# Eight cores, cross attention and a factored layer: x ahead of the second part of Wk, other warm-up products

## The chip, the cores and the metric

The kernel runs on the eight cores of one Trainium2 chip, with 4 of the 32 batches on each; every core runs the same program on its own data. The metric is the device time in microseconds, which ends with the slowest of the eight cores.

## What is computed

x and ctx are 32 x 64 x 512, a batch with 64 channels and 512 positions. Everything is f32.

```python
def xattn(q, k, v, Wq, Wk, Wv, Wo, bo, g):           # 8 heads of 64
    qh, kh, vh = Wq @ q, Wk @ k, Wv @ v               # 64 channels -> 512, per batch
    qh = softmax(qh, over the 64 of a head) / 8
    kh = softmax(kh, over the 512 positions)
    context = kh @ vh.T                               # per head, 64 x 64
    out = Wo @ (context.T @ qh) + bo
    return out / max(norm over channels, 1e-12) * g * 8

x = x + xattn(layernorm(x), ctx, ctx, ...)
W = U_top*relu(S_top*alpha+beta) @ Vh_top + U_tail*S_tail @ Vh_tail + U_r*S_r*relu(D) @ R @ V_r
x = x + layernorm(x) @ W.T + bias                     # 512 -> 512
```

## The kernel before

Two batches of 64 channels fill the 128 partitions: a pair, and there are two pairs per core. The keys' side makes 16 blocks: k_logit (L407) multiplies one 128-column part of Wk by the raw context of a pair, one product of 64 rows for each of its two batches, into two banks ps_kl; VectorE takes the negative maximum of each (k_maximum, L751), ScalarE the exponent (k_exponent, L625), TensorE turns the result (k_turn, L419), and ScalarE copies it out. The queries' side starts with the layer norm of x: VectorE x_stats (L734), x_moments, x_variance, GpSimd x_rstd (L343), VectorE x_normal (L746), and then q_logit (L456), which multiplies the normalised x by Wq. Maxima, exponents, sums, reciprocals, a scaling on GpSimd and a turn follow for 16 blocks. Then come the attention's output products (o_all, o_part), the norm, the weight matrix of the second layer out of its factors (w_product) and its application (ffn_all, ffn_half).

Each engine works through a list of steps that is written out by hand (TENSOR_ORDER L58, SCALAR_ORDER, VECTOR_ORDER L82, POOL_ORDER) and waits on semaphores. TensorE's list begins warm_up0, k_logit0, warm_up1, k_turn0, k_logit1, k_turn1, q_logit0; VectorE's begins k_maximum0, k_maximum1, x_stats0, x_moments0, x_variance0, x_normal0; ScalarE's begins k_exponent0, k_exponent1, k_copy0.

All loads are issued by SyncE (L315 to L330) on one queue, one after the other: the context of pair 0, Wk in two parts (WK_PARTS L131: its first 128 columns, then the other 384), x of pair 0, Wq, and the rest. k_logit0 waits for the context and for Wk's first part, k_logit1 for the second part; x_stats0 waits for x.

The warm-ups are products whose result nobody reads (warm_up, L610): eight ahead of k_logit0 and four behind it (WARM_UPS L104). Their operand is the first quarter of U_hi, of type fp32r, which VectorE fills with zeros (L956) before it does anything else; TensorE and ScalarE wait for that (semaphore warm_ok). ScalarE's first activation (L725) only loads its table. An f32 product stands in the trace as two records of half the work each, an fp32r product as one.

Of the kernel before, what the change touches and what calls it, by code (L numbers as in the profile page):

```python
# [8 lines left out]
ACT = mybir.ActivationFunctionType  # L9
AX = mybir.AxisListType  # L10
F32 = mybir.dt.float32
F32R = mybir.dt.float32r

P = 128
# [86 lines left out]
    q_norm10 v_low1 q_norm11 v_low2 v_low3 norm_pow0 q_norm12 residual0 g_bias1 q_norm13 q_norm14 q_norm15 x1_low0  # L101
    norm_pow1 x1_rstd0 norm_pow2 norm_pow3 x1_rstd1
""")
WARM_UPS = 8, 4  # L104

SHIFTED = 4

# [17 lines left out]
def half(h):  # L125
    return slice(h * N // 2, (h + 1) * N // 2)
# [3 lines left out]
FIRST_C, FIRST_WK, FIRST_X, FIRST_WQ = range(4)  # L130
# [12 lines left out]
def xattn_ffn(nc, first, second, vo_w, ctx_t, cols, r4, bias, v_t, u_t, x_t, out):  # L143
    es = ExitStack()
    with es:
        def sb(name, shape, dt=F32):
            return es.enter_context(nc.sbuf_tensor(name, shape, dt))

        def sem(name):
            return es.enter_context(nc.semaphore(name))  # L150
# [6 lines left out]
        ps_kt = es.enter_context(nc.psum_tensor("ps_kt", [P, 2, BANK], F32))  # L157
# [8 lines left out]
        scratch = sb("scratch", [P, 1])  # L166
# [23 lines left out]
        U_hi = sb("U_hi", [P, R_TILES, N], F32R)  # L190
# [6 lines left out]
        x_pair = sb("x_pair", [P, PAIRS, N])  # L197
# [44 lines left out]
        x_landed = [sem(f"x_landed{p}") for p in range(PAIRS)]  # L242
# [7 lines left out]
        v_hi_ok, u_hi_ok, u_lo_ok = sem("v_hi_ok"), sem("u_hi_ok"), sem("u_lo_ok")  # L250
        v_mean_ok, v_cen_ok, vr_mean_ok = sem("v_mean_ok"), sem("v_cen_ok"), sem("vr_mean_ok")
        v_lo_ok = [sem(f"v_lo_ok{r}") for r in range(R_TILES)]
        core_ok, bm_ok, rank_ok, warm_ok = sem("core_ok"), sem("bm_ok"), sem("rank_ok"), sem("warm_ok")

        x_st, x_mv, x_var, x_rs = sem("x_st"), sem("x_mv"), sem("x_var"), sem("x_rs")
        x_nrm_ok = sem("x_nrm_ok")
# [57 lines left out]
        @block.sync  # L314
        def _(sp):  # L315
            sp.dma_start(c_in[:, 0, :], first[:, FIRST_C, :]).then_inc(c_landed[0], 16)
            for i, at in enumerate(WK_PARTS):
                sp.dma_start(wk_sb[:, at], first[:, FIRST_WK, at]).then_inc(wk_in[i], 16)
            sp.dma_start(x_pair[:, 0, :], first[:, FIRST_X, :]).then_inc(x_landed[0], 16)
            sp.dma_start(wq_sb[:], first[:, FIRST_WQ, :]).then_inc(wq_in, 16)  # L320
            sp.dma_start(vo_sb[:], vo_w).then_inc(vo_in, 16)
            sp.dma_start(cols_sb[:], cols).then_inc(cols_in, 16)
            sp.dma_start(ctxT[:], ctx_t).then_inc(ctxT_in, 16)
            sp.dma_start(c_in[:, 1, :], second[:, 0, :]).then_inc(c_landed[1], 16)
            sp.dma_start(x_pair[:, 1, :], second[:, 1, :]).then_inc(x_landed[1], 16)
            sp.dma_start(r4_sb[:], r4).then_inc(r4_in, 16)
            sp.dma_start(v_sb[:], v_t).then_inc(v_in, 16)
            sp.dma_start(u_sb[:], u_t).then_inc(u_in, 16)
            sp.dma_start(bias_bc[:], bias.to_broadcast([P, N])).then_inc(bc_in, 16)
            sp.dma_start(xT[:], x_t).then_inc(xT_in, 16)  # L330
            sp.wait_ge(y_ok[0], 1)
            sp.dma_start(out[0], y[0][:]).then_inc(y_out, 16)
            for h in range(2):
                sp.wait_ge(y_ok[1], h + 1)
                sp.dma_start(out[1, :, half(h)], y[1][:, half(h)]).then_inc(y_out, 16)
            sp.wait_ge(y_out, 16 * 3)

        @block.gpsimd
        def _(pool):
# [29 lines left out]
            def residual(_):  # L369
                pool.wait_ge(xT_in, 16)  # L370
                pool.wait_ge(os_ok, 1)
                pool.tensor_tensor(x1T[0][:], o_g[0][:], xT[:, 0, :], ALU.add).then_inc(x1_ok[0], 1)
                last[0] = (x1_ok[0], 1)

            def x1_low(_):
                pool.wait_ge(x1_hi_ok[0], 1)
                pool.tensor_tensor(x1T_lo[0][:], x1T[0][:], x1T_hi[0][:], ALU.subtract).then_inc(x1_lo_ok[0], 1)
                last[0] = (x1_lo_ok[0], 1)
# [27 lines left out]
        def _(pe):  # L406
# [105 lines left out]
            def o_part(n):  # L512

                _, at, js = tail_part(n)
                wait(pe, q_sb, 2 * CHUNKS + 2 * (js[-1] + 1))
                if n == 1:
                    pe.wait_ge(g_sb, 2)
                elif n == 2:
                    pe.wait_ge(st_ok[0], 1)
                    pe.wait_ge(x1b_ok[0], 1)  # L520
                for t in range(TILES):
                    last = o_product(1, t, o_bank[n][:, out_at(n)], span(js))
                last.then_inc(o_mm[1], 1)
# [85 lines left out]

            def warm_up(n):  # L610

                pe.wait_ge(warm_ok, 1)
                for i in range(WARM_UPS[n]):
                    pe.matmul(ps_kt[:, 0, :], U_hi[:, 0, 0:P], U_hi[:, 0, :], start=True, stop=True)  # L614

            steps = {"k_logit": k_logit, "k_turn": k_turn, "m_product": m_product, "g_product": g_product,
                     "q_logit": q_logit, "q_shift": q_shift, "q_turn": q_turn, "o_all": o_all, "o_part": o_part,
# [7 lines left out]
        def _(act):  # L625
# [95 lines left out]
                act.wait_ge(m_mm, PAIRS)  # L721
                act.activation(W_hi[:, i, :], w_bank[i % 2][:], ACT.Copy).then_inc(w_hi_ok[i], 1)

            act.wait_ge(warm_ok, 1)
            act.activation(scratch[:], U_hi[:, 0, 0:1].bitcast(F32), ACT.Exp)  # L725
            steps = {"vo_scale": vo_scale, "k_exponent": k_exponent, "k_copy": k_copy, "m_copy": m_copy, "q_exponent": q_exponent,
                     "q_copy": q_copy, "v_sum": v_sum, "v_centre": v_centre, "v_high": v_high, "rank_sum": rank_sum, "rank_right": rank_right, "u_high": u_high, "o_copy": o_copy, "o_square": o_square,
                     "x1_high": x1_high, "w_high": w_high}
# [4 lines left out]
        def _(dve):  # L733
# [219 lines left out]
                dve.scalar_tensor_tensor(out=y[p][:, cols], in0=ps[:, cols], scalar=rstd2[:, p:p + 1],  # L953
                                         in1=x1b[p][:, cols], op0=ALU.mult, op1=ALU.add).then_inc(y_ok[p], 1)

            dve.memset(U_hi[:, 0, :].bitcast(F32), 0.0).then_inc(warm_ok, 1)  # L956
            dve.wait_ge(ident_ok, 1)
            dve.tensor_copy(ident_r[:], ident[:]).then_inc(ident_ok, 1)
            steps = {"x_stats": x_stats, "x_moments": x_moments,
# [11 lines left out]
def build():  # L971
    nc = bass.Bass("TRN2", target_bir_lowering=False)

    def arg(name, shape):
        return nc.dram_tensor(name, shape, F32, kind="ExternalInput").ap()

    out = nc.dram_tensor("out", [PAIRS, P, N], F32, kind="ExternalOutput").ap()
    xattn_ffn(nc, arg("first", [P, 4, N]), arg("second", [P, 2, N]), arg("vo_w", [P, TILES, 2, C]),
              arg("ctx_t", [P, BATCH, CHUNKS, C]), arg("cols", [P, COLS]), arg("r4", [R_ROWS, R4_COLS]),
              arg("bias", [1, N]), arg("v_t", [P, R_TILES, N]), arg("u_t", [P, R_TILES, N]),  # L980
              arg("x_t", [P, PAIRS, N]), out)
    return nc
# [49 lines left out]
```

## Time and profile before

| | us |
|---|---|
| median of 3 runs | 88.29 (88.25 to 90.18) |
| the profiled execution, whole | 88.03 |
| its longest core span (core 6) | 86.5 |
| the spans of all cores | 85.1 to 86.5 |
| TensorE busy on core 6 | 76.9 |
| VectorE, ScalarE, GpSimd busy | 68.8, 56.6, 35.2 |

A span runs from the first to the last instruction of a core; the whole time has the start and the end of the launch around it. TensorE's busy time has pipelined products in it, so it is not time at the engine's peak. Times in rows are counted from the start of the core's span.

### The profile page before, as it was taken

Reading aid. Unit: us, or ns where it says so; the run is one execution under the profiler, and the core shown is the slowest. Engines: PE = TensorE matmul, PEld = TensorE weight load, DVE = VectorE, ACT = ScalarE, POOL = GpSimd, SP = SyncE. Lnnn points to the kernel's source line nnn. Section 1 sums busy time; section 2 is a strip of 40 time slices with the busy share of each in tenths; the row PEclk is TensorE's granted clock in tenths of the full one; section 3 lists DMA queues with packets and bytes.
Section 4 is the critical chain, followed back from the end, with each engine's and each line's share of the span. In section 5 each row is a group of like instructions: output and inputs, shape, how many; then the busy total and the mean of one; then the engine's idle time right before and its main releaser. Section 6 shows DMA issues by size and latency. Waiting matters only on the chain.

```text
span 86.5 us, 2027 instructions; the slowest of 8 cores (85.1 to 86.5 us)
## 1 busy us (share of the span) xinstructions
PE 76.9 (89%) x565; PEld 46.3 (54%) x565; DVE 68.8 (80%) x153; ACT 56.6 (65%) x126; POOL 35.2 (41%) x40
## 2 busy tenths in 40 slices
PE   1989579788989999999999999977999999999870
PEld 1743337243535264548434535736887768777660
DVE  3204676699899989999999999999599968468970
ACT  1501847699999999999999999990205755533100
POOL 5200020045091404540904690990849668427020
DMA  0679999999510000000000000000000000000023
GB/s 7 139 67 234 384 320 311 227 330 326 224 42 0 0 0 0 8 0 0 0 0 0 8 4 4 4 0 0 0 0 0 8 0 0 0 0 0 31 99 124
DMA packets 2531, 6.27 MB, mean 72 GB/s; under 512 B 276, under 2 KB 916, under 8 KB 2264
## 3 DMA queue, kind: packets, MB, share of 16 engines
q1 hardware_dynamic: 2520, 6.13, 24.4%
q8 instruction: 5, 0.08, 0.4%
q14 instruction: 6, 0.05, 0.2%
HBM read 5.61 MB, written 0.52 MB: 71 GB/s over the span
## 4 chain that ended last, share of the span: by engine, by line
PE 59%; DVE 12%; issue 9%; DMA 8%; ACT 4%; POOL 2%; SPq 1%; DVEq 1%; ACTq 0%; POOLq 0%
PE ps_kl L559 12%; DMA x_pair<-first 8%; PE ps_q L469 7%; PE ps_mo L499 6%; PE ps_kl L416 6%; PE ps_qt L489 5%; PE ps_kt L427 5%; PE ps_mo L441 4%; DVE U_lo L817 3%; PE ps_q L567 3%; PE ps_kt L493 2%; ACT VO L646 2%; DVE sum_q L773 1%; ACT ek L630 1%; PE ps_qt L499 1%
## 5 line engine op out<-in xcount | busy, mean ns | idle before, releaser
L352 POOL TENSOR_TENSOR qn<-eq,rec_q 128x512 f32<-128x512 f32 x16 | 16.6, 1042 | 23.1 <-DVE rec_q L777 20.7
L630 ACT ACTIVATE ek<-ps_kl,neg_max_k 128x512 f32<-128x512 f32 x16 | 10.9, 689 | 5.6 <-DVE neg_max_k L753 5.6
L753 DVE TENSOR_REDUCE neg_max_k<-ps_kl 128x1 f32<-128x512 f32 x16 | 10.3, 679 | 4.9 <-PE ps_kl L416 4.9
L773 DVE TENSOR_REDUCE sum_q<-eq 128x8 f32<-128x512 f32 x16 | 10.7, 678 | 1.9 <-ACT eq L658 1.6
L636 ACT ACTIVATE ekT<-ps_kt 128x512 f32<-128x512 f32 x16 | 9.6, 602 | 2.0 <-PE ps_kt L427 1.9
L427 PEld LDWEIGHTS ps_kt<-ident,ek 64*128 64x128 f32 x128 | 5.8, 138 | 8.3 <-issue 8.3
L416 PE MATMUL ps_kl<-c_in,wk_sb 64*128 64x512 f32 x32 | 9.5, 668 | 0.8 <-ACT ek L630 0.6
L661 ACT ACTIVATE eq<-eq 128x512 f32<-128x512 f32 x12 | 7.3, 633 | 4.0 <-DVE eq L768 4.0
L469 PE MATMUL ps_q<-wq_sb,x_nrm 64*128 64x512 f32 x32 | 8.8, 624 | 1.1 <-DVE x_nrm L748 0.6
L427 PE MATMUL ps_kt<-ident,ek 64*128 64x64 f32 x128 | 7.2, 230 | 1.5 <-ACT ek L630 0.7
L762 DVE TENSOR_REDUCE neg_max_f<-ps_q 128x8 f32<-128x512 f32 x12 | 7.8, 672 | 0.0
L768 DVE TENSOR_TENSOR eq<-ps_q,neg_max_f 128x512 f32<-128x512 f32 x12 | 7.8, 680 | 0.0
L559 PE MATMUL ps_kl<-U_hi,V_hi 128*128 128x512 f32 x16 | 6.7, 420 | 1.0 <-DVE U_lo L817 1.0
L441 PE MATMUL ps_mo<-ekT,ctxT 128*64 128x512 f32 x32 | 7.5, 601 | 0.0
L358 POOL TENSOR_TENSOR V_lo<-v_sb,V_hi 128x512 fp32r<-128x512 f32 x4 | 5.5, 1392 | 3.4 <-ACT V_hi L686 3.4
L614 PE MATMUL ps_kt<-U_hi 128*128 128x512 f32 x12 | 4.9, 570 | 1.9 <-DVE U_hi L956 1.9
L559 PE MATMUL ps_kl<-U_lo,V_hi 128*128 128x512 f32 x16 | 6.3, 392 | 0.0
L559 PE MATMUL ps_kl<-U_hi,V_lo 128*128 128x512 f32 x16 | 6.2, 390 | 0.0
L670 ACT ACTIVATE qT<-ps_kt 128x512 f32<-128x512 f32 x7 | 4.1, 591 | 2.9 <-PE ps_kt L493 2.9
L489 PEld LDWEIGHTS ps_qt<-ident,qn 128*128 128x128 f32 x36 | 3.8, 140 | 4.2 <-issue 4.0
L489 PE MATMUL ps_qt<-ident,qn 128*128 128x128 f32 x36 | 5.9, 286 | 0.1
L365 POOL TENSOR_TENSOR rnorm<-ssq_c,minus_half 128x2 f32<-128x2 f32 (+2 forms) x4 | 4.3, 1088 | 3.8 <-DVE ssq_c L884 3.8
(142 smaller groups left out, 156.2 us busy)
## 6 DMA issues: line engine op xcount, KB each, us to landing
v_sb<-v_t SPq DMA_DIRECT2D x1, 1024.0 KB, 14.3
u_sb<-u_t SPq DMA_DIRECT2D x1, 1024.0 KB, 16.3
ctxT<-ctx_t SPq DMA_DIRECT2D x1, 512.0 KB, 8.3
xT<-x_t SPq DMA_DIRECT2D x1, 512.0 KB, 17.3
r_sb<-r SPq DMA_DIRECT2D x1, 290.6 KB
c_in<-first SPq DMA_DIRECT2D x1, 256.0 KB, 3.8
x_pair<-first SPq DMA_DIRECT2D x1, 256.0 KB, 6.9
wq_sb<-first SPq DMA_DIRECT2D x1, 256.0 KB, 7.0
```

Of the source, the lines that this page charges most:

```text
L352: pool.tensor_tensor(qn[v % 2][:], eq[v % 3][:], rec_q[:, v, :].unsqueeze(2).to_broadcast([P, HEADS, DH]), ALU.mult).then_inc(q_norm, 1)
L416: last = pe.matmul(ps_kl[b][:], wk_sb[rows_of(b), at], c_in[rows_of(b), p, :], start=True, stop=True)
L427: last = pe.transpose(ps_kt[:, h, j * C:(j + 1) * C], ek[k % 4][r, j * P:(j + 1) * P], ident[r, r])
L441: last = pe.matmul(ps_mo[b * C:(b + 1) * C, :], ctxT[:, 2 * p + b, j, :], ekT[2 * p + b][:, j, :], start=(j == 0), stop=(j == CHUNKS - 1))
L469: last = pe.matmul(ps_q[b][:], x_nrm[rows_of(b), p, at], wq_sb[rows_of(b), :], start=True, stop=True)
L489: last = pe.transpose(ps_qt[:, t * P:(t + 1) * P], qn[v % 2][:, 2 * t:2 * t + 2, :], ident[:])
L559: pe.matmul(ps[:], a[:, r, i * P:(i + 1) * P], b[:, r, :], start=(r == 0 and a is V_hi and b is U_hi), stop=False)
L630: act.activation(ek[k % 4][:], ps_kl[k % 2][:], ACT.Exp, bias=neg_max_k[:, k:k + 1], accum_out=sum_k[:, b // 2, t, b % 2:b % 2 + 1]).then_ ...
L636: act.activation(ekT[b][:, :, t * P:(t + 1) * P].rearrange("p j (h i) -> p j h i", h=2), ps_kt[:, :, 0:BANK // 2].rearrange("p h (j i) -> ...
L753: dve.tensor_reduce(neg_max_k[:, k:k + 1], ps_kl[k % 2][:], AX.X, ALU.max, negate=True).then_inc(k_max, 1)
L762: dve.tensor_reduce(maxima[:], heads(ps_q[v % 2][:]), AX.X, ALU.max, negate=True).then_inc(q_max, 1)
L773: dve.tensor_reduce(sum_q[:, v, :], eq[v % 3][:], AX.X, ALU.add).then_inc(q_sum, 1)
```

## The change

Three things. SyncE sends x of pair 0 between Wk's two parts, no longer behind the second. The warm-ups are 6 and 2 in number; both operands are now a constant 1.0 of type f32, one column that is always there (written ahead of the program's first barrier) and is read 128 and 256 times over, and a product has 256 columns in place of 512. VectorE's filling of U_hi and the semaphore warm_ok go; ScalarE's first activation reads the same constant.

```diff
-WARM_UPS = 8, 4
+WARM_UPS = 6, 2
...
             for i, at in enumerate(WK_PARTS):
                 sp.dma_start(wk_sb[:, at], first[:, FIRST_WK, at]).then_inc(wk_in[i], 16)
-            sp.dma_start(x_pair[:, 0, :], first[:, FIRST_X, :]).then_inc(x_landed[0], 16)
+                if i == 0:
+                    sp.dma_start(x_pair[:, 0, :], first[:, FIRST_X, :]).then_inc(x_landed[0], 16)
...
             def warm_up(n):
 
-                pe.wait_ge(warm_ok, 1)
+                one = nc.const_aps.tensor(1.0, (P, 1), F32)
                 for i in range(WARM_UPS[n]):
-                    pe.matmul(ps_kt[:, 0, :], U_hi[:, 0, 0:P], U_hi[:, 0, :], start=True, stop=True)
+                    pe.matmul(ps_kt[:, 0, 0:2 * P], one.to_broadcast([P, P]), one.to_broadcast([P, 2 * P]), start=True, stop=True)
...
-            act.wait_ge(warm_ok, 1)
-            act.activation(scratch[:], U_hi[:, 0, 0:1].bitcast(F32), ACT.Exp)
+            act.activation(scratch[:], nc.const_aps.tensor(1.0, (P, 1), F32), ACT.Exp)
...
-            dve.memset(U_hi[:, 0, :].bitcast(F32), 0.0).then_inc(warm_ok, 1)
             dve.wait_ge(ident_ok, 1)
```

## Rows read from the trace of the kernel before

**Rows 1.** The cores: span and granted clock of five of the eight.
```profile
core 0: 86.2 us, clock 1.000
core 1: 85.1 us, clock 1.000
...
core 4: 86.4 us, clock 0.997
core 5: 86.3 us, clock 1.000
core 6: 86.5 us, clock 1.000
```

**Rows 2.** The chain that ended last, core 6: start, length, what.
```profile
2.44 6.85 DMA x_pair<-first
...
9.38 0.71 DVE st L736
...
12.15 1.13 PE ps_q L469 x4
```

**Rows 3.** Timeline of core 6: start, length, instruction, [idle before <-releaser].
```profile
0.52 0.10 POOL L972 MEMSET const-float32-1.0<- 128x1 f32 x1
...
1.07 0.38 SPq L316 DMA_DIRECT2D c_in<-first  x1
...
1.24 0.48 DVE L956 MEMSET U_hi<- 128x512 f32 x1 [1.24 <-PEq L972]
...
1.88 3.75 PE L614 MATMUL ps_kt<-U_hi 128*128 128x512 f32 x8 [1.88 <-DVE U_hi L956]
...
5.90 1.64 PE L416 MATMUL ps_kl<-c_in,wk_sb 64*128 64x512 f32 x4 [0.27 <-DMA wk_sb<-first]
...
7.46 1.19 PE L614 MATMUL ps_kt<-U_hi 128*128 128x512 f32 x4
7.64 1.29 DVE L753 TENSOR_REDUCE neg_max_k<-ps_kl 128x1 f32<-128x512 f32 x2 [4.90 <-PE ps_kl L416]
...
9.35 0.46 PE L427 MATMUL ps_kt<-ident,ek 64*128 64x64 f32 x8 [0.70 <-ACT ek L630]
9.38 0.69 DVE L736 BATCH_NORM_STATS2 st<-x_pair 128x6 f32<-128x512 f32 x1 [0.46 <-DMA x_pair<-first]
...
10.16 1.13 PE L416 MATMUL ps_kl<-c_in,wk_sb 64*128 64x512 f32 x4 [0.35 <-ACT ek L630]
```

**Rows 4.** The same chain later on: products of 512 columns, f32 and fp32r.
```profile
28.44 1.87 PE ps_mo L441 x8
...
60.76 2.73 PE ps_kl L559 x12
```

**Rows 5.** Timelines of cores 0, 1, 4 and 5: k_logit0 and x_stats0 of each.
```profile
6.66 1.13 PE L416 MATMUL ps_kl<-c_in,wk_sb 64*128 64x512 f32 x4 [1.09 <-DMA wk_sb<-first]
...
9.10 0.68 DVE L736 BATCH_NORM_STATS2 st<-x_pair 128x6 f32<-128x512 f32 x1
...
5.56 1.13 PE L416 MATMUL ps_kl<-c_in,wk_sb 64*128 64x512 f32 x4
...
8.01 0.68 DVE L736 BATCH_NORM_STATS2 st<-x_pair 128x6 f32<-128x512 f32 x1
...
5.88 1.84 PE L416 MATMUL ps_kl<-c_in,wk_sb 64*128 64x512 f32 x4 [0.26 <-DMA wk_sb<-first]
...
9.04 0.68 DVE L736 BATCH_NORM_STATS2 st<-x_pair 128x6 f32<-128x512 f32 x1
...
5.74 2.08 PE L416 MATMUL ps_kl<-c_in,wk_sb 64*128 64x512 f32 x4
...
9.14 0.68 DVE L736 BATCH_NORM_STATS2 st<-x_pair 128x6 f32<-128x512 f32 x1
```

**Rows 6.** DMA issues, size and us to landing: Wk's second part (core 6), x (core 1).
```profile
wk_sb<-first SPq DMA_DIRECT2D x1, 192.0 KB, 6.6
...
x_pair<-first SPq DMA_DIRECT2D x1, 256.0 KB, 4.4
```

More of the change, by code:

```diff
@@ L252, in xattn_ffn @@
         v_lo_ok = [sem(f"v_lo_ok{r}") for r in range(R_TILES)]
-        core_ok, bm_ok, rank_ok, warm_ok = sem("core_ok"), sem("bm_ok"), sem("rank_ok"), sem("warm_ok")
+        core_ok, bm_ok, rank_ok = sem("core_ok"), sem("bm_ok"), sem("rank_ok")
         x_st, x_mv, x_var, x_rs = sem("x_st"), sem("x_mv"), sem("x_var"), sem("x_rs")
```

## The prediction

> **What bounds the kernel now.** The cores are read first: eight spans between 85.1 and 86.5 us [rows 1]. The program ends with its slowest core, so an edit counts only by what it does to the latest of eight. The profiled execution took 88.03 us, that is 1.53 us outside the longest span (core 6, 86.5); the runs shown have their median at 88.29, 0.26 above it.
>
> Next comes the chain that ended last on core 6 [rows 2]. It opens with 6.85 us of waiting for x_pair (sent at 2.44, landed at 9.29), goes through the statistics (9.38), POOL's power and x_nrm to the first query product at 12.15. From there TensorE hardly stops. So the start of x_stats0 sets the end: from it to the end of the span core 6 takes 86.5 - 9.38 = 77.1 us, core 0 86.2 - 9.10 = 77.1, core 1 85.1 - 8.01 = 77.1, core 5 77.2 and core 4 77.3 or 77.4 [rows 1, 3, 5]. What moves x_stats0 by t moves that core's end by t, give or take 0.2.
>
> But x_stats0 stands third on DVE, behind k_maximum0 and 1, 1.29 us together, which wait for both halves of k_logit0 [rows 3]. On core 6 they ended at 8.93 and DVE then idled 0.46 for x. On cores 0, 1, 4 and 5 the row of x_stats0 shows no idle at all before it [rows 5]: there x had landed, and k_logit0 decides. From the end of k_logit0 to x_stats0 they need 1.31 to 1.32 (core 0: 6.66 + 1.13 = 7.79, then 9.10; core 1: 6.69, 8.01; core 4: 7.72, 9.04; core 5: 7.82, 9.14).
>
> **k_logit0 before.** The eight warm-ups start at 1.88, 0.16 after DVE's memset ended, and take 3.75 [rows 3]. The last ended streaming about 5.5, and k_logit0 follows at 5.56 on core 1, or when Wk's first part lands (5.90 on core 6, 6.66 on core 0). Its length differs: 1.13 on cores 0 and 1, 1.84 on core 4, 2.08 on core 5 [rows 5]. I read this as TensorE's clock. The rows grant 1.00 everywhere, from before the first product on, and do not resolve the beginning, but a warm-up takes 3.75/8 = 0.47 where twelve products of the same shape take 2.73 later, 0.23 each [rows 4]: the lower level, 1.2 GHz, against 2.4. Core 5 ran k_logit0 all at the lower level. For a product that starts there and is overtaken by the rise, length = 1.13 + 0.457 x (time until the rise), since 1 - 1.13/2.08 = 0.457: so the rise came at 5.88 + 0.71/0.457 = 7.4 on core 4 and at 5.90 + 0.51/0.457 = 7.0 on core 6, not before 7.7 on core 5, and before 5.6 on core 1. All had begun warming at the same time: the moment of the rise differs by over 2 us from core to core.
>
> **The change, part by part.**
>
> *Start of the warm-ups.* The wait on DVE's memset goes (0.48 us that began at 1.24). The constant of 1.0 is written at 0.52 to 0.62, ahead of the barrier. SP issues its first work at 1.07, DVE at 1.24 [rows 3], so TensorE begins at 1.1 to 1.3; I take 1.2, 0.68 earlier. ACT's table load starts earlier too, at nothing: ACT has no work before k_maximum0, which begins at 7.64. DVE loses 0.48 of memset at nothing: it idles 4.90 until 7.64.
>
> *Length.* The operands become f32. Four f32 products of 512 columns (m_product, two side by side) show as eight records in 1.87 us [rows 4], so one pair streams in 0.93; one product with 256 columns costs half, 0.47, or 0.43 without issue, and at the lower level 2.08/1.13 = 1.84 to 2 times that: 0.86. Six cost 5.1 to 5.2 where eight cost 3.75. Bounds: if the f32 form cost no more per column than the old one, 0.23 each, 1.4 in all; if a product over the full array could not use the second half of a pair's time better than one over half of it, 0.93 x 6 = 5.6. I take 5.15, the nearest row. Started at 1.2 plus some 0.25 of filling and draining, k_logit0 can start at 6.6 if the clock does not rise in between: 1.0 later than core 1 now, 0.7 later than core 6, and 0.06 earlier than core 0, which waits for Wk anyway. If it rises at r before 6.6, what is left goes at twice the pace, and warm-ups end at r + (6.6 - r)/2: for r = 5.5 at 6.05.
>
> *k_logit0 itself.* Starting later, it has less left at the lower level. Core 4 with the same rise at 7.4: 1.13 + 0.457 x 0.8 = 1.50, end 8.10 (was 7.72), x_stats0 at 9.42, +0.38. Core 5: 1.13 + 0.457 x 1.1 = 1.63, end 8.23, +0.41. Core 6 with its rise at 7.0: 1.31, end 7.91, x_stats0 at 9.23 by the others' 1.32: 0.15 less than now, because there x is no longer waited for. Core 0: unchanged.
>
> *Does the rise come earlier?* TensorE starts 0.68 earlier and stays busy. Between nothing and 0.68 forward on every core, or a whole step on some: the cores differ by over 2 us though they started alike, so the rise is not simply a fixed time after the start. The Trainium skill ("TensorE: Matmul & The Clock Gate", Part 1: The HAM clock gate) says that the default is the throttled clock, that activity releases it, and that the moment varies from run to run of one kernel; the durations above agree (1.13 to 2.08 for the same product). By that rule each execution draws its eight moments anew. I let about half of the 0.68 come through on the late cores: 0.34 x 0.457 = 0.16 off k_logit0, which leaves core 4 and 5 at +0.2 to +0.25.
>
> *Warm-ups after k_logit0.* Two of 256 f32 columns at the full clock: 2 x 0.47 = 0.9, against 1.19 for four now. They end near 8.6 and the next product waits for ACT's first exponent, 9.35: hidden, 0.7 to spare. If the clock fell for want of them, k_turn0 and k_logit1 would pay up to 0.46 + 1.13 more; against that stands that the same gap, 8.65 to 9.35, is there now and k_logit1 behind it still takes 1.13 [rows 3].
>
> *x ahead of Wk's second part.* Both still go through SP's queue, 0.47 apart, and nothing else is moved past anything. Wk's second part took from 1.97 to 8.6 to land and x to 9.29 on core 6 [rows 2, 6]: 256 KB in the last 0.7. In its place x, 64 KB larger, lands at about 8.6 + 0.2 = 8.8; between 6.8 (2.44 + 4.4, where core 1's x landed [rows 6]) and 9.29 (no gain). Wk's second part then lands where x does now, 9.3, and is wanted by k_logit1 at 10.16: 0.9 to spare, hidden. The Trainium skill ("DMA: Bandwidth & Descriptors", Queues, rings and completion order) has each engine take its descriptors in the order of the ring, but completions not in order of issue; by that rule x might land no earlier for the swap, which is the bound of 9.29. At that bound x_stats0 of core 6 starts at 9.38 as now, and the sum below is 0.05 higher.
>
> **Sum.** Gain: 0.46 on cores where x was late, nothing elsewhere. Cost: up to 0.4 where the warm-ups push k_logit0 and the clock is late. Slowest core then: core 6 at 86.35, core 4 or 5 at 86.3 to 86.8. I take 86.45, which is the execution's 88.03 less 0.05, and from the median 88.29: 88.2 us. The chain's next late thing is k_logit0 and no longer x.
>
> **Rivals.**
> *The warm-ups hold k_logit0 back and the clock does not come earlier* (slower side). Place: k_logit0 starts at 6.6 on all cores whose Wk is there at 5.6 to 5.9. It decides from a rise later than about 7.2. Price +0.38 to +0.41 on cores 4 and 5, slowest 86.7: 88.5 us. For it: late rises on three of the cores shown. Against: 0.68 us more of activity ahead of it.
> *The clock rises earlier everywhere*: warm-ups end before 6, k_logit0 starts with Wk's landing and takes 1.13; core 0's 7.79 is then the latest, x_stats0 9.1 and the span 86.2 (77.1 more): 0.3 less, 88.0; with luck in landing times 0.5 less, 87.8. Against: core 0's late Wk stays.
> *The warm-ups don't do what they say*: at 1.4 us in all they end at 2.9, TensorE idles till 5.9 or 6.7, and k_logit0 runs at 2.08: core 0 ends it at 8.74, +0.95, and the next products pay as well, 89.2 to 89.7.
> *Wk's second part late*: were it to land after 10.2, k_logit1 and, 0.6 later, q_logit0 slip with it; at 11.2 that is +0.4 and 88.6. Against: 0.9 to spare on the latest core.
>
> **How the numbers follow.** Forecast 0.50, held-back warm-ups 0.22, earlier clock 0.17, no real warm-ups 0.04, late Wk 0.04, something unseen 0.03. The first three reach from 87.8 to 88.6; run-to-run differences of landing and clock in the median add some 0.2 each way, so 87.5 to 88.9. Two per cent, 1.8 us, is about what a measurement of this kernel can tell from no change; only cheap warm-ups with more lost behind them come near it. Faster by over 2% 0.02, within 0.95, slower 0.03.
>
> **What would show it.** Right: first product at 1.1 to 1.3; 12 records of about 0.43 apart where the clock is low; k_logit0 at 6.0 to 6.7; no idle before x_stats0 on any core and no x_pair in the chain; 77.1 to 77.4 from it to the end. Wrong: DVE still waiting for x, k_logit1 waiting for Wk, warm-ups over before 4, or a time outside the 77.

## The result, and the profile after

Over 22 runs each the changed kernel has its median at 87.73 us and the kernel before at 88.86. The ratio is 0.9884, with a 95% interval of 0.9863 to 0.9905: 1.2% or 1.0 us faster, clear of the noise and inside the 2% that were called no change. The profiled execution's longest span is 86.2 us where it was 86.5, with 87.75 us for the whole against 88.03. So the two profiled executions differ by 0.3 us and the medians by 1.1. Most of the change lies in what one profiled execution doesn't show. Executions in which some core lost TensorE's clock for long are left out of all ratios here.

The spans of the changed kernel, core by core:

```profile
core 0: 85.8 us, clock 0.996
core 1: 86.0 us, clock 0.998
core 2: 85.6 us, clock 1.000
core 3: 85.7 us, clock 0.995
core 4: 85.7 us, clock 1.000
core 5: 85.8 us, clock 1.000
core 6: 85.4 us, clock 1.000
core 7: 86.2 us, clock 0.997
```

The chain that ended last (core 7, its first pieces: start, length, what):

```profile
1.10 5.46 PE ps_kt L615 x12
6.55 1.44 PE ps_kl L417 x4
...
8.09 0.70 DVE neg_max_k L753
...
10.57 1.13 PE ps_kl L417 x4
...
12.03 1.09 PE ps_q L470 x3
```

Before, this chain opened with 6.85 us of x [rows 2]. Now it opens with the warm-ups themselves, goes through k_logit0, the first maximum and the keys' exponents to k_logit1 (10.57) and q_logit0 (12.03), and x stands nowhere in it. So x_stats0 is no longer on this chain. It still starts a fixed time after k_logit0, and serves below as a mark of how late a core is.

The timeline of the same core answers to [rows 3] (start, length, instruction, idle before it and who ended it):

```profile
1.10 5.46 PE L615 MATMUL ps_kt<-const-float32-1.0 128*128 128x256 f32 x12 [1.10 <-PEq L971]
1.97 0.42 SPq L320 DMA_DIRECT2D x_pair<-first  x1
...
6.48 1.48 PE L417 MATMUL ps_kl<-c_in,wk_sb 64*128 64x512 f32 x4
7.89 1.14 PE L615 MATMUL ps_kt<-const-float32-1.0 128*128 128x256 f32 x4
8.09 1.29 DVE L753 TENSOR_REDUCE neg_max_k<-ps_kl 128x1 f32<-128x512 f32 x2 [5.35 <-PE ps_kl L417]
9.29 0.69 DVE L736 BATCH_NORM_STATS2 st<-x_pair 128x6 f32<-128x512 f32 x1
```

Warm-ups start at 1.10 in place of 1.88 and are twelve records of the f32 kind. k_logit0 starts at 6.48, right behind them, with no idle ahead of it. It takes 1.48 us, so the clock rose while it ran. The row of x_stats0 shows no idle, as it does on all eight cores now, where core 6 had 0.46 before. x_stats0 starts at 9.29 on this core, 0.09 earlier than the latest of before.

The loads of core 4, size and us from issue to landing, answer to [rows 6]:

```profile
x_pair<-first SPq DMA_DIRECT2D x1, 256.0 KB, 4.0
...
wk_sb<-first SPq DMA_DIRECT2D x1, 192.0 KB, 7.7
```

On this core Wk's second part, 192 KB, is what lands late, and x ahead of it does not.

One more difference isn't in these rows. From x_stats0 to the end it was 77.1 to 77.4 us on the cores of [rows 1] (mean of eight 77.17); now it is 86.2 - 9.29 = 76.9 (mean 76.87). These 0.3 us come from steps that the change doesn't touch, 12 to 13 us after x_stats0.

### The profile page after: what moved, and what is told of

It reads as the page before. It is cut to its first block, busy times and chain, and to the rows that moved or that the text cites. A ratio compares the mean times of both kernels' runs of the same rounds, so it can differ in the third digit from the quotient of the medians.

```text
span 86.2 us, 2031 instructions; the slowest of 8 cores (85.4 to 86.2 us)
## 1 busy us (share of the span) xinstructions
PE 78.3 (91%) x569; PEld 47.5 (55%) x569; DVE 68.2 (79%) x152; ACT 56.5 (66%) x126; POOL 35.2 (41%) x40
## 4 chain that ended last, share of the span: by engine, by line
PE 60%; DVE 13%; issue 12%; ACT 7%; POOL 3%; DVEq 1%; ACTq 0%; POOLq 0%
PE ps_kl L417 9%; PE ps_q L470 7%; PE ps_mo L500 6%; PE ps_kt L615 6%; PE ps_kl L560 6%; PE ps_qt L490 5%; PE ps_kt L428 5%; PE ps_mo L442 4%; DVE U_lo L817 3%; PE ps_q L568 3%; ACT ek L631 3%; POOL G_sb L385 1%; DVE sum_q L773 1%; ACT VO L647 1%; PE ps_kt L494 1%
## 5 line engine op out<-in xcount | busy, mean ns | idle before, releaser
L615 PE MATMUL ps_kt<-const-float32-1.0 128*128 128x256 f32 x16 | 6.6, 585 | 1.1 <-PEq L971 1.1
L615 PEld LDWEIGHTS ps_kt<-const-float32-1.0 128*128 128x128 f32 x16 | 4.5, 296 | 2.9 <-issue 2.0
```

The lines of the kernel that those rows point to most:

```text
L615: pe.matmul(ps_kt[:, 0, 0:2 * P], one.to_broadcast([P, P]), one.to_broadcast([P, 2 * P]), start=True, stop=True)
```

## The experiments

Each ran against the kernel before on the same chip, in three sets of four kernels, each set on another chip: the first four rows; 4 + 2, the first 5 + 2, 8 + 2 and the ten old warm-ups; and the rest. "x_stats0 to the end" is the mean over the cores of the profiled execution that kept their clock.

| kernel | ratio, 95% interval | x_stats0 to the end |
|---|---|---|
| before, again | 1.0012 (0.9972 to 1.0053) | 77.17 |
| x ahead only | 0.9941 (0.9907 to 0.9974) | 77.18 |
| warm-ups only | 0.9933 (0.9899 to 0.9967) | 76.88 |
| changed + a VectorE memset | 0.9873 (0.9820 to 0.9925) | 76.97 |
| changed, 4 + 2 warm-ups | 0.9922 (0.9874 to 0.9970) | 76.93 |
| changed, 5 + 2 | 0.9840 (0.9800 to 0.9880), 0.9899 (0.9833 to 0.9965) | 76.9 |
| changed, 6 + 2 again | 0.9898 (0.9868 to 0.9927) | 76.84 |
| changed, 8 + 2 | 0.9992 (0.9969 to 1.0015) | 76.88 |
| x ahead, 10 + 4 of the old warm-ups | 0.9952 (0.9928 to 0.9975) | 77.17 |
| changed, 5 + 0 | 1.0068 (1.0018 to 1.0117) | 76.7 to 78.2 |
| changed, none | 1.0147 (1.0043 to 1.0251) | 77.8 to 79.3 |

**The kernel before, again.** No edit.

> The kernel before against itself, for its spread by core. Theory A (x lands late on the slowest core of most executions): ratio 1.00; the longest span is typically 87 us or more, well above the 86.5 of the profiled execution, and in the profile the slowest core is one on which x_stats0 waits for x or for a late k_logit0. Theory B (the slowest core is set by the clock's rise alone): longest span 86.3 to 86.7 in nearly all executions.

The ratio is 1.0012. The longest span was 87.3 in the median of its runs in the ratio, 0.8 above the execution from which I predicted. The profile shows x late on three cores, two of them here (core 1, then core 6):

```profile
10.19 0.69 DVE L736 BATCH_NORM_STATS2 st<-x_pair 128x6 f32<-128x512 f32 x1 [2.29 <-DMA x_pair<-first]
...
10.03 0.69 DVE L736 BATCH_NORM_STATS2 st<-x_pair 128x6 f32<-128x512 f32 x1 [1.53 <-DMA x_pair<-first]
```

The waits are 2.29 and 1.53 us, and 1.17 on core 0, where the first profile's worst was 0.46. Core 4 of this execution reached 87.1 the other way: Wk at 6.61, k_logit0 2.08 us long, x_stats0 at 10.01. Theory A holds for x, and theory B has its case too.

**Only x ahead.**

```diff
             for i, at in enumerate(WK_PARTS):
                 sp.dma_start(wk_sb[:, at], first[:, FIRST_WK, at]).then_inc(wk_in[i], 16)
-            sp.dma_start(x_pair[:, 0, :], first[:, FIRST_X, :]).then_inc(x_landed[0], 16)
+                if i == 0:
+                    sp.dma_start(x_pair[:, 0, :], first[:, FIRST_X, :]).then_inc(x_landed[0], 16)
```

> The kernel before with only x sent ahead of Wk's second part. Theory A: most of the gain, ratio 0.990 to 0.994 (0.5 to 0.9 us), no core with x_stats0 waiting for x. Theory B: 0.998 to 1.000. VectorE's idle of 0.42 us before q_total2 stays in both, since its instructions are those of before.

0.9941, and x_stats0 waits for x on none of the eight cores. The latest core (3) is now held by k_logit0:

```profile
1.87 3.75 PE L615 MATMUL ps_kt<-U_hi 128*128 128x512 f32 x8 [1.87 <-DVE U_hi L957]
...
6.35 2.08 PE L417 MATMUL ps_kl<-c_in,wk_sb 64*128 64x512 f32 x4 [0.72 <-DMA wk_sb<-first]
8.36 1.89 PE L615 MATMUL ps_kt<-U_hi 128*128 128x512 f32 x4
...
9.74 0.68 DVE L737 BATCH_NORM_STATS2 st<-x_pair 128x6 f32<-128x512 f32 x1
```

The warm-ups were over 0.72 us before Wk landed. k_logit0 took 2.08, and even the four warm-ups behind it took 1.89 where [rows 3] have 1.19. After the idle ahead of k_logit0 the clock was still at its lower level, 1.2 GHz, while they ran. The idle is not the whole of it: core 6 took 2.08 with none ahead of it, and cores 2 and 4, with 1.00 and 1.06 us of idle, took 1.13; their warm-ups had taken 3.40 and 3.47 in place of 3.75, so there the clock had risen before the idle. Late products like this one are what the new warm-ups mend.

**Only the warm-ups.** The changed kernel with x behind Wk's second part.

```diff
-                if i == 0:
-                    sp.dma_start(x_pair[:, 0, :], first[:, FIRST_X, :]).then_inc(x_landed[0], 16)
+            sp.dma_start(x_pair[:, 0, :], first[:, FIRST_X, :]).then_inc(x_landed[0], 16)
```

> The changed warm-ups and no memset on VectorE, but x behind Wk's second part as before. Theory A: a small gain, ratio 0.995 to 0.998: about 0.25 us from the idle of 0.42 us before q_total2 that goes with the memset, nothing from k_logit0. Theory B: 0.988 to 0.992, as the whole change.

0.9933: more than theory A gave it, and less than the whole change. k_logit0 took 1.13 to 1.51 on all cores. The slowest core that waited for x and kept its clock (core 6, 87.6):

```profile
10.70 0.69 DVE L735 BATCH_NORM_STATS2 st<-x_pair 128x6 f32<-128x512 f32 x1 [1.17 <-DMA x_pair<-first]
```

The two halves are 0.0059 and 0.0067 and add up to 0.0126, against 0.0116 for the change: about equal, and each mends a different kind of late core. Of the 0.0067, some 0.003 are the 0.3 us behind x_stats0, which come with the warm-ups' edits and have nothing to do with a late core.

**A memset back on VectorE.**

```diff
+        spare = sb("spare", [P, BANK])
...
+            dve.memset(spare[:], 0.0)
             dve.wait_ge(ident_ok, 1)
```

> The changed kernel plus one VectorE memset of 128x512 into a tile nobody reads, at the place where the old one stood, so that VectorE has as many instructions as before. If the idle of 0.42 us before q_total2 hangs on the number of instructions ahead of it, it comes back on all eight cores and the time from x_stats0 to the end goes from 76.9 to 77.1 or more: ratio 0.991 to 0.992 in place of 0.988. If it hangs on something else (timing of loads), the idle stays away and the ratio is 0.988.

Half of this held. VectorE's idle ahead of q_total2 did come back on all eight cores, but the time to the end rose by only 0.1, less than the 0.2 or more expected. The ratio's interval, 0.9820 to 0.9925, is too wide to tell either from no rise. Core 0 of before, of the changed kernel and of this one, in this order (q_total2 on DVE, k_copy and q_copy0 on ACT; ahead of the first the exponents q_exponent2 and 3):

```profile
20.65 1.08 ACT L658 ACTIVATE eq<-ps_q 128x512 f32<-128x512 f32 x2
...
21.60 0.62 ACT L636 ACTIVATE ekT<-ps_kt 128x512 f32<-128x512 f32 x1
21.77 1.28 DVE L773 TENSOR_REDUCE sum_q<-eq 128x8 f32<-128x512 f32 x2 [0.42 <-ACT eq L658]
22.34 0.60 ACT L667 ACTIVATE qT<-ps_qt 128x512 f32<-128x512 f32 x1
```

```profile
21.22 1.28 DVE L773 TENSOR_REDUCE sum_q<-eq 128x8 f32<-128x512 f32 x2
21.47 0.62 ACT L637 ACTIVATE ekT<-ps_kt 128x512 f32<-128x512 f32 x1
...
21.95 0.63 ACT L668 ACTIVATE qT<-ps_qt 128x512 f32<-128x512 f32 x1
```

```profile
21.16 0.62 ACT L638 ACTIVATE ekT<-ps_kt 128x512 f32<-128x512 f32 x1
21.32 1.28 DVE L774 TENSOR_REDUCE sum_q<-eq 128x8 f32<-128x512 f32 x2 [0.42 <-ACT eq L660]
21.64 0.63 ACT L669 ACTIVATE qT<-ps_qt 128x512 f32<-128x512 f32 x1
```

The 0.42 on DVE stands in the first and the third. What goes with the 0.2 to 0.25 us is on ACT: q_copy0 starts 0.74 after the copy ahead of it began in the first (21.60 to 22.34) and 0.48 in the other two. ACT has one instruction less in the changed kernel and here, the wait for warm_ok; the two kernels with the old ACT instructions (x ahead only, ten old warm-ups) keep 77.17. That an instruction more on ACT brings the gap back was not tried, and TensorE's list lost its waits and warm-ups at the same time, so the cause on ACT is argued and only its size measured.

**Four, five and eight warm-ups ahead of k_logit0.**

```diff
-WARM_UPS = 6, 2
+WARM_UPS = 4, 2
```

and in the same way 8, 2 and 5, 2.

> The changed kernel with four warm-ups ahead of k_logit0 in place of six. They end near 4.9. If what counts is that TensorE stays busy until Wk lands (theory C), the gap to 5.6 to 6.6 delays the clock's rise, k_logit0 takes up to 2.08 us on some core and x_stats0 starts at 9.7 to 10.0 there: longest span 86.7 to 87.0, ratio 0.993 to 0.996. If the early start alone counts (theory D), the rise is as early as with six and the ratio is 0.986 to 0.989.

0.9922. Core 1 shows the price of ending early:

```profile
1.10 3.75 PE L615 MATMUL ps_kt<-const-float32-1.0 128*128 128x256 f32 x8 [1.10 <-PEq L971]
6.14 2.08 PE L417 MATMUL ps_kl<-c_in,wk_sb 64*128 64x512 f32 x4 [1.28 <-DMA wk_sb<-first]
...
9.53 0.68 DVE L736 BATCH_NORM_STATS2 st<-x_pair 128x6 f32<-128x512 f32 x1
```

1.28 us of idle ahead of Wk, and k_logit0 at 2.08 us all at 1.2 GHz. Three more cores show 2.08, behind 0.95 to 1.09 us of idle. The other four took 1.13 behind gaps that are as long, 1.20 to 1.52; core 2:

```profile
6.33 1.13 PE L417 MATMUL ps_kl<-c_in,wk_sb 64*128 64x512 f32 x4 [1.47 <-DMA wk_sb<-first]
```

So the gap costs where the clock had not risen by its start, and nothing where it had. Early warm-ups alone don't give the 0.986 to 0.989 of theory D on four cores of eight, and the ratio leans to theory C, but its interval (0.9874 to 0.9970) covers values of both. x_stats0 is a little earlier than C expected.

> The changed kernel with eight warm-ups ahead of k_logit0. At the lower level they would end at 8.2; with the rise at r they end at (8.2 + r)/2, so between 6.4 and 7.8, and k_logit0 then takes 1.13 everywhere. Holding k_logit0 back shows at full price: latest x_stats0 at 9.9 to 10.2, longest span 86.8 to 87.1, ratio 0.992 to 0.997. If a fully busy TensorE were worth more than the delay, the ratio would stay at 0.988.

0.9992, all of the gain gone. Core 4:

```profile
1.10 6.74 PE L615 MATMUL ps_kt<-const-float32-1.0 128*128 128x256 f32 x16 [1.10 <-PEq L971]
7.77 1.13 PE L417 MATMUL ps_kl<-c_in,wk_sb 64*128 64x512 f32 x4
...
10.22 0.69 DVE L736 BATCH_NORM_STATS2 st<-x_pair 128x6 f32<-128x512 f32 x1
```

k_logit0 starts 1.3 us later than with six and is 0.35 shorter, and the latest x_stats0 is 0.93 later (10.22 against 9.29). That holding back costs this much was expected; the ratio is beyond the expected 0.992 to 0.997, and x_stats0 at the slow end of its range.

> The changed kernel with five warm-ups ahead of k_logit0: at the lower level they end at 5.6, just where Wk's first part lands on the quickest cores. Theory C: within 0.002 of the changed kernel's 0.988, a little better where Wk is early, worse where it lands at 6.6. If holding back were the larger price: 0.984 to 0.986.

0.9840 in six runs, so it was run again beside the changed kernel:

> Five warm-ups ahead of k_logit0, again, beside the changed kernel on the same chip. By theory C they end at 5.6 at the latest, 0.86 before six, so on cores whose Wk lands by then k_logit0 starts up to 0.8 earlier: ratio 0.983 to 0.987, 0.2 to 0.5 us better than the changed kernel. If the last run's 0.984 was luck in landing times: 0.987 to 0.989.

> The changed kernel again, for comparison with five warm-ups: 0.987 to 0.990, longest span near 86.2 in nearly all executions, since k_logit0 starts at 6.49 or a little before on every core.

0.9899 and 0.9898: five and six can't be told apart. The second profile shows why. Five gain where Wk is early and nothing where it is late (core 7, then core 6):

```profile
1.10 4.60 PE L615 MATMUL ps_kt<-const-float32-1.0 128*128 128x256 f32 x10 [1.10 <-PEq L971]
5.63 1.86 PE L417 MATMUL ps_kl<-c_in,wk_sb 64*128 64x512 f32 x4
...
6.90 1.13 PE L417 MATMUL ps_kl<-c_in,wk_sb 64*128 64x512 f32 x4 [1.55 <-DMA wk_sb<-first]
```

On core 7 five end 0.86 us sooner than six would, and k_logit0 is 0.4 longer than 1.48 as more of it is ahead of the rise. On core 6 Wk landed at 6.9, and no count of warm-ups helps. The first 0.984 came on another chip, with the latest Wk at 5.8, so it was in part luck in landing times.

**Ten of the old warm-ups.** The kernel before with x ahead, and:

```diff
-WARM_UPS = 8, 4
+WARM_UPS = 10, 4
```

> The kernel before with x ahead of Wk's second part and ten of the old warm-ups in place of eight: they start at 1.88 and end near 6.4, as the new six do, but start 0.78 later. Theory C (only the busy stretch up to Wk's landing counts): ratio 0.989 to 0.991, 0.2 us of the rest being the idle that TensorE and VectorE have with the old number of instructions. Theory D (the early start counts): some core has its rise at 7.5 to 8, k_logit0 there takes 1.7 to 1.9 us from 6.4, x_stats0 at 9.6: ratio 0.992 to 0.994.

0.9952, just beyond the slow end of theory D. The latest core (0):

```profile
1.87 4.61 PE L615 MATMUL ps_kt<-U_hi 128*128 128x512 f32 x10 [1.87 <-DVE U_hi L957]
6.41 1.75 PE L417 MATMUL ps_kl<-c_in,wk_sb 64*128 64x512 f32 x4
...
9.49 0.68 DVE L737 BATCH_NORM_STATS2 st<-x_pair 128x6 f32<-128x512 f32 x1
```

The warm-ups end when the new ones do, but started 0.77 later, and k_logit0 is 1.75 where the longest with the early start was 1.48. By this row the early start is worth 9.49 - 9.29 = 0.2 us on the latest core; 0.3 more are the 77.17 against 76.87. Together these are 0.5 of the 88, or 0.006, which is what lies between 0.9952 and the changed kernel's 0.9884 and 0.9898. The 0.2 rests on one core in each of two executions.

**Fewer still.** WARM_UPS = 5, 0, and then 0, 0.

> Five warm-ups ahead of k_logit0 and none behind it. If the two behind it keep the clock up through the wait for ScalarE (theory C), some cores lose the upper level between 7 and 12 us and the ratio goes to 1.00 or above with single cores 2 to 5 us late; if they are only cover, 0.983 to 0.987 as with two.

1.0068. The busy time and granted clock of core 1 in three stretches (columns: stretch and length, busy time and count of PE, PEld, DVE, ACT and POOL, then the granted clock, DMA share, GB/s):

```profile
7.30:10.50 3.20, 0.96 (x12) 0.66 (x12) 2.23 (x5) 2.02 (x5) 0.25 (x1) 1.00 0.97 286
10.80:14.00 3.20, 3.20 (x16) 1.23 (x12) 1.83 (x3) 1.53 (x4) 0.01 (x1) 0.50 1.03 314
14.20:20.00 5.80, 5.15 (x66) 2.76 (x66) 4.51 (x9) 3.83 (x11) 0.50 (x1) 1.00 1.02 320
```

TensorE was busy 0.96 of 3.20 us, and the clock was granted at half in the stretch behind it. Five cores show such a fall, and each has 0.8 to 1.4 us more from x_stats0 to the end. That is less than the 2 to 5 us expected for single cores, and the ratio came out as expected. The two warm-ups behind k_logit0, which I had costed at nothing, are worth 1.7% here (1.0068 against 0.9899).

> No warm-ups at all. k_logit0 starts with Wk's landing, 5.0 to 6.6, and takes 2.08 on every core; the products up to 12 us and some beyond run at the lower level too, with waits between them: x_stats0 at 9.2 to 10.0 and 1 to 3 us more after it, ratio 1.01 to 1.04. If the clock did not matter in this stretch: 0.99.

1.0147, in the expected range. k_logit0 takes 2.08 on every core, and 0.9 to 2.4 us more are lost behind x_stats0.

## Why the prediction came out as it did

The time of 87.73 lies in the range of 87.5 to 88.9, and the change stayed within 2%. The size of the gain was not met: I had 0.1 us and it was 1.0. The range was wide enough to hold 88.8 as well, which is what the kernel before, at 88.86 in 22 runs and not at 88.29, would have given with my 0.1. So the time within the range says little for the sum. By its steps:

- *x_stats0 sets the end, 77.1 us after it.* Right as a measure: within each kernel with warm-ups on both sides of k_logit0 the cores that kept their clock agree to 0.4 or better, but for one at 77.3 with five warm-ups. Not right as a cause for every core, since the chain of the changed kernel reaches q_logit0 without x_stats0. Wrong as a constant: it fell to 76.9. That term, 0.3 of the 1.0 us, was not in the sum. I had costed the removed memset and wait at nothing since their engines were idle at the time, and did not ask what one instruction less does further down.
- *Gain where x was late: 0.46, and the sum's "I take 86.45".* This step failed. The mechanism was right, its size was that of one execution. The 86.45 isn't even what the terms give: with +0.22 and +0.25 for cores 4 and 5 they come to 86.6, that is 0.1 slower than the execution and no gain. x was also said to land at 8.8; it landed 3.9 to 4.6 us after its issue at 1.97, by 6.6 on every core. In other executions of the kernel before x was waited for 1.17 to 2.29 us and the longest span is 87.3. The sum was made against a favourable draw and its difference carried over to a median that isn't one; x ahead alone measured 0.0059, 0.5 us. The 0.26 between the profiled execution and the median of three runs was already a sign.
- *Start of the warm-ups:* 1.2 taken, 1.10 measured.
- *Length:* 5.15 taken from the f32 pairs; 1.10 to 6.49, that is 5.4 with filling where the clock stayed down, right. k_logit0 started at 6.49 at the latest on cores with Wk there; 6.6 was said.
- *k_logit0 itself:* 1.50 was worked out for the late rise, 1.48 was the longest.
- *Does the rise come earlier:* half of 0.68 was assumed. The latest rise moved from beyond 7.7 to 6.48 + 0.35/0.457 = 7.2, and ten old warm-ups, which start late, have 1.75 for 1.48. The assumed half was near, as far as single executions tell. What I missed is the other use of the length: it covers the wait for Wk. With the old eight, or the new four, k_logit0 ran at 2.08 us behind gaps of 0.7 to 1.3 us, on those cores whose clock had not risen before the gap. I had priced the holding back (right: eight cost 1.0 us) and only a later rise against it.
- *Warm-ups after k_logit0* hidden (and worth more than the nothing I gave them, as the run without them shows), and *Wk's second part* not late for the slowest core: both held. On core 4 k_logit1 waited 0.57 us for it, with its x_stats0 early enough for that not to count.
- *The bound of no gain from the swap* (x at 9.29 as before) was not met: x took 6.0 us or more to land on 11 of 24 cores in the three profiles of the old order, and on 4 of 88 in the eleven of the new one. The rule weighed there, of the Trainium skill ("DMA: Bandwidth & Descriptors", Queues, rings and completion order), that each engine takes its descriptors in the order of the ring, agrees with these counts: x no longer stands behind the late part. The other rule ("TensorE: Matmul & The Clock Gate", Part 1: The HAM clock gate, also of the Trainium skill), that the rise varies from run to run, agrees with the traces: on core 6 the eight warm-ups of the kernel before took 3.75 us in one execution and 3.41 in the other, and k_logit0 took 1.13 to 2.08 us among the cores of one execution.
- Of the rivals, the one with the clock earlier everywhere was nearest by its number, 87.8 with luck in landing times, and not by its course: no warm-ups ended before 6 in the changed kernel's profile, and k_logit0 started behind them and not with Wk. The held-back one was there with six warm-ups too, on all eight cores, but hid behind the gains; with eight it took all of them.

## What to carry to other kernels

When the end is the latest of several cores, take the size of a wait from several executions, or from the spread of the cores, and not from the one profiled: what was 0.46 us in the first profile was up to 2.29 in the next, and in all three profiles of the old order the slowest core was one that waited for x. Choose warm-ups by where they end: here near the landing of the first operand, since shorter ones left 2.08 us products behind a gap on four of eight cores, and two more than six cost 0.93 us on the latest core. And if an instruction is taken out, compare the rest of each engine's list, not only its neighbourhood.

## What the runs showed of the hardware

- Wk's second part, 192 KB in rows of 1.5 KB, took 6.0 us or more to land on 10 of 24 cores behind Wk's first part and on 40 of 88 behind x. x, with rows of 2 KB, was late on 4 of 88 when ahead of it. Whether the size of its rows does that was not tried.
- VectorE's idle ahead of q_total2 stands on every core of every kernel with that memset (40 cores), and on none without it, so it hangs on an instruction 20 us earlier. It isn't a fixed time. q_total2 needs q_exponent2 alone, which had ended; with the memset q_total2 starts 0.03 to 0.05 us after the end of the next exponent, q_exponent3, on all 40, and without it 0.38 before that end (eight of eight cores of the changed kernel). On core 0 above q_exponent3 ends at 20.65 + 1.08 = 21.73 and q_total2 starts at 21.77. The idle is 0.42 us where VectorE gets there early, and 0.24 on core 1 of the first experiment, which had run at half clock and got there later:

```profile
26.25 1.09 ACT L658 ACTIVATE eq<-ps_q 128x512 f32<-128x512 f32 x2 [0.86 <-PE ps_q L477]
...
27.37 1.28 DVE L773 TENSOR_REDUCE sum_q<-eq 128x8 f32<-128x512 f32 x2 [0.24 <-ACT eq L658]
```

  Why VectorE goes on only with the next exponent isn't in the trace.
- A late x can cost far more than its wait. Core 1 of the first experiment, the one that waited 2.29 us, in the same columns as above:

```profile
9.00:11.50 2.50, 1.37 (x12) 0.80 (x12) 1.03 (x3) 1.08 (x2) 0.00 (x0) 1.00 0.97 353
12.00:25.00 13.00, 11.84 (x74) 5.69 (x74) 7.62 (x14) 6.77 (x17) 1.19 (x2) 0.50 0.88 273
26.00:60.00 34.00, 33.53 (x257) 16.61 (x257) 32.95 (x69) 33.34 (x75) 14.55 (x15) 1.00 0.01 3
```

TensorE was busy 1.37 of 2.50 us around the end of the wait for x (x_stats0 starts at 10.19), and was then granted half its clock from 12 to 25 us, though busy 91% of them (11.84 of 13). From x_stats0 to the end this core needed 91.6 - 10.19 = 81.4 us, 4.3 more than the others. Of the five profiled cores that waited over 1 us for x, one more lost the clock behind it (core 5 with the warm-ups only, 1.4 us more to the end), and three did not.
